# Mamba block with AdaLN and a binarized FFN on eight cores: VectorE's operands moved to the banks, pair tiles state by state, norms on ScalarE

## The diff under test

- VectorE's operations between two SBUF operands get one of them from the banks: dt stays in the bank in which the projection left it (VectorE clips it there in place), and dtu and the suffix sums read it there. The suffix sum of the pair becomes two scans of 512, and a zero column takes the place of the second operand. ScalarE copies the own chunk's dt to SBUF for its decays.
- The pair drives that VectorE makes are those of states 0, 1, 8 and 9, both halves (8 of 32, as before). For them TensorE spreads B of both chunks into two adjacent banks by a product with a selection matrix, and the DMA of those B blocks is left out. VectorE makes 2 drives of the first stage (4 before) and none of the third (1 before); the others are GpSimd's.
- Pair tiles run state by state: half 0 and half 1 of state 0, then of state 1, and so on. B blocks come free in that order.
- The multiply and the reduction to one number are one tensor_tensor_reduce instead of a scalar_tensor_tensor with an accumulator, and it takes the state so far as its initial value, so that its result in the pair stage is the carry.
- The normalisation of chunks 2 and 3 (8 operations 128x128) goes from VectorE to ScalarE, with a shift that GpSimd works out. The three last columns of a chunk for the next one's convolution come from the transposed bank.
- The gates of the output and of the FFN are folded in the banks; their places among the tiles, and those of the projections' parts, are moved.

```diff
-PE_SPREAD = 2
+HEAD_SPREAD = 2
...
-DVE_DRIVES = ((0, 1, 14, 31), (2, 4, 6, 12, 14, 20, 22, 30), (11,))
-AHEAD = (2, 1, 2)
+PE_BLOCKS = (0, 4)
+PE_STATES = tuple(k * PER_BLOCK + j for k in PE_BLOCKS for j in range(PER_BLOCK))
+AHEAD = 2
...
+def half_state(ph, i):
+    if ph == 1:
+        return i % HALF, i // HALF
+    return divmod(i, NSTATE)
+def column(ph, i):
+    half, n = half_state(ph, i)
+    return half * NSTATE + n
 def dve_drives(ph, i):
-    return i in DVE_DRIVES[ph]
+    if ph == 0:
+        return i < HEAD_SPREAD
+    return ph == 1 and half_state(ph, i)[1] in PE_STATES
...
+for i_ in range(TILES):
+    if dve_drives(1, i_):
+        DVE_AT.setdefault(divmod(TILES + i_ - AHEAD, TILES), []).append((1, i_))
...
+        dt_own = log_t[:, OWN % 2, :, :]
...
+        stage_ps = ctx.enter_context(nc.psum_tensor("stage_ps", [P, 2, CH], F32))
+        bank_a, bank_b = bank("a")[:], bank("b")[:]
+        bank_y, bank_c = stage_ps[:, 0, :], stage_ps[:, 1, :]
...
-        bc_sb = sb("bc_sb", [2 * NSTATE, 2, CH])
+        bc_sb = sb("bc_sb", [2 * NSTATE, NCH, CH])
...
+            if dve_drives(ph, i):
+                eng.wait_ge(S["b_pair"], PE_STATES.index(n) + 1)
+                eng.tensor_tensor(whole, dtu[:, first:first + n_chunks, half, :], stage_ps[:], ALU.mult
+                                  ).then_inc(done, 1)
+                return
+            eng.wait_ge(b_full[n // PER_BLOCK], b_loads(n // PER_BLOCK, first + n_chunks - 1))
...
             for k in range(BLOCKS):
                 wait_b_used(k, 0)
-                spread(2, k, 0, b_place(2), b_full)
-                if k + BLOCKS // 2 < BLOCKS:
-                    spread(1, k + BLOCKS // 2, 0, b_place(1), b_full)
+                if k not in PE_BLOCKS:
+                    spread(2, k, 0, b_place(2), b_full)
...
+            def normalise(c):
+                act.wait_ge(S["ln1_shift"], 2 * (c - 1))
+                for t in range(TT):
+                    act.activation(xn[:, c, t, :], x_in[:, c, t, :], ACT.Identity, scale=rs1[:, c, t:t + 1],
+                                   bias=shift1[:, c, t:t + 1]).then_inc(S["norm_act"], 1)
+            def keep_own_dt(half):
+                act.wait_ge(S["dtu_done"], HALF * OWN + half + 1)
+                act.activation(dt_own[:, half, :], dt_banks[OWN][half], ACT.Copy).then_inc(S["own_dt"], 1)
...
+                        act.wait_ge(S["suffix_done"], HALF * 2)
+                        for half in range(HALF):
+                            states = slice(half * NSTATE, (half + 1) * NSTATE)
+                            last = act.activation(bank_b[:, states], a_c[:, states], ACT.Exp,
+                                                  scale=dt_pair[:, half, 0:1])
+                        last.then_inc(S["span_done"], 1)
...
+                dve.scalar_tensor_tensor(dt_banks[c][half], log_t[:, c % 2, half, :], SOFT_TOP,
+                                         dt_banks[c][half], ALU.min, ALU.max).then_inc(S["dt_done"], 1)
...
+            def suffix_scan(whole, c, half, first, initial, done):
+                dve.wait_ge(S["dt_done"], HALF * c + half + 1)
+                dve.tensor_tensor_scan(whole[:, half, first:first + CH][:, ::-1], dt_banks[c][half][:, ::-1],
+                                       zero[:].to_broadcast([P, CH]), initial, ALU.add, ALU.add).then_inc(done, 1)
             def suffix_sums(ph, half):
-                last, whole = (0, dt_first) if ph == 0 else (OWN - 1, dt_pair)
-                dve.wait_ge(S["dtu_done"], HALF * last + half + 1)
-                back = whole[:, half, 0:PHASES[ph][1] * CH][:, ::-1]
-                dve.tensor_tensor_scan(back, back, back, 0.0, ALU.add, ALU.max).then_inc(S["suffix_done"], 1)
+                if ph == 0:
+                    suffix_scan(dt_first, 0, half, 0, 0.0, S["suffix_done"])
+                    return
+                suffix_scan(dt_pair, 2, half, CH, 0.0, S["suffix_part"])
+                dve.wait_ge(S["suffix_part"], half + 1)
+                suffix_scan(dt_pair, 1, half, 0, dt_pair[:, half, CH:CH + 1], S["suffix_done"])
...
-                dve.scalar_tensor_tensor(da, da, 1.0, drive[:, q % RING, 0:PHASES[ph][1] * CH], ALU.mult, ALU.mult,
-                                         accum_out=part[:, ph, i:i + 1]).then_inc(S["scan_done"], 1)
-            def old_states(half):
-                states = slice(half * NSTATE, (half + 1) * NSTATE)
-                dve.wait_ge(S["span_done"], half + 1)
-                dve.tensor_tensor(span_decay[:, states], span_decay[:, states], part[:, 0, states], ALU.mult
-                                  ).then_inc(S["old_done"], 1)
-            def carry_states(half):
-                states = slice(half * NSTATE, (half + 1) * NSTATE)
-                dve.wait_ge(S["scan_done"], TILES + (half + 1) * NSTATE)
-                dve.wait_ge(S["old_done"], half + 1)
-                dve.tensor_tensor(carry[:, states], span_decay[:, states], part[:, 1, states], ALU.add
-                                  ).then_inc(S["carry_done"], 1)
+                col = column(ph, i)
+                initial, result = (0.0, part) if ph == 0 else (old[:, col:col + 1], carry)
+                dve.tensor_tensor_reduce(da, da, drive[:, q % RING, 0:PHASES[ph][1] * CH], 1.0, initial, ALU.mult,
+                                         ALU.add, result[:, col:col + 1]).then_inc(S["scan_done"], 1)
+            def old_states():
+                dve.wait_ge(S["span_done"], 1)
+                dve.wait_ge(S["scan_done"], TILES)
+                dve.tensor_tensor(old[:], bank_b[:, 0:TILES], part[:], ALU.mult).then_inc(S["old_done"], 1)
+                dve.wait_ge(S["old_done"], 1)
...
-                        if i == NORM_AT[c]:
-                            normalise(1, x_tile(c), mv1[:, c], rs1[:, c], xn[:, c], c)
-                        if i == H_AT[c]:
-                            front_h(c)
-                            front_halo(c)
...
+            def fold_gates():
+                gate = bank_a[:, 0:2 * DM].rearrange("p (k d) -> p k d", k=2)
                 dve.wait_ge(S["g_sign"], 1)
-                dve.tensor_scalar(gate_sign[:], gate_sign[:], -1.0, None, ALU.add).then_inc(S["g_sign"], 1)
-                dve.wait_ge(S["g_sign"], 2)
                 dve.wait_ge(S["g_abs"], 1)
-                dve.scalar_tensor_tensor(gate[:], gate_abs[:], 0.25, gate_sign[:], ALU.max, ALU.mult
-                                         ).then_inc(S["gate_r"], 1)
-            def setup_epilogue():
+                dve.scalar_tensor_tensor(gate, gate, 0.5, gate_sign[:], ALU.max, ALU.mult).then_inc(S["gate_r"], 1)
                 dve.wait_ge(S["gate_r"], 1)
                 dve.wait_ge(S["ld_ffn"], 64)
-                dve.tensor_tensor(wout_ga[:], wout[:], gate[:, 0, :].unsqueeze(1).to_broadcast([P, HALF, DM]), ALU.mult)
-                dve.tensor_tensor(b2_gb[:], b2_row[:], gate[0:1, 1, :], ALU.mult)
+                dve.tensor_tensor(wout_ga[:], wout[:], gate[:, 0:1, :].to_broadcast([P, HALF, DM]), ALU.mult)
+                dve.tensor_tensor(b2_gb[:], b2_row[:], bank_a[0:1, DM:2 * DM], ALU.mult).then_inc(S["gate_used"], 1)
...
+            for j in range(1, len(PE_BLOCKS)):
+                at = PE_BLOCKS[j] * PER_BLOCK
+                dve.tensor_copy(pick[:, j * PER_BLOCK:(j + 1) * PER_BLOCK, :],
+                                ident[0:2 * NSTATE, at:at + PER_BLOCK].unsqueeze(2).to_broadcast(
+                                    [2 * NSTATE, PER_BLOCK, P])).then_inc(S["pick_r"], 1)
             dve.wait_ge(S["a_exp"], 1)
             dve.tensor_scalar(a_c[:], a_c[:], -1.0, None, ALU.mult).then_inc(S["a_ready"], 1)
+            for half in range(HALF):
+                last = dve.tensor_scalar(diag_d[:, half, :], ident[:], d_c[:, half:half + 1], None, ALU.mult)
+            last.then_inc(S["diag_r"], 1)
...
+            def spread_pair(j):
+                pe.wait_ge(S["pick_r"], j // PER_BLOCK + 1)
+                if j == 0:
+                    pe.wait_ge(S["suffix_done"], HALF * 2)
+                    pe.wait_ge(S["bc_evac"], OWN)
+                else:
+                    pe.wait_ge(S["drive_dve"], HEAD_SPREAD + HALF * j)
+                for c in (1, 2):
+                    last = pe.matmul(stage_ps[:, c - 1, :], pick[:, j, :], bc_sb[:, c, :], start=True, stop=True)
+                last.then_inc(S["b_pair"], 1)
...
+            spread_pair(0)
             transposes(OWN)
+            spread_pair(1)
+            pe.wait_ge(S["old_done"], 1)
             in_x(OWN)
             in_z()
             proj_bc(OWN)
+            spread_pair(2)
             proj_dt(OWN, 0)
+            spread_pair(3)
             proj_dt(OWN, 1)
```

More of the change, by code:

```diff
@@ L98, with block_end, b_loads @@
 BY_POOL = [q + 1 - n for q, n in enumerate(BY_DVE)]
+def block_end(ph, k):
+    last = (k + 1) * PER_BLOCK - 1
+    return ph * TILES + (last * HALF + HALF - 1 if ph == 1 else (HALF - 1) * NSTATE + last)
+def b_loads(k, chunk):
```

(39 more changed lines are left out.)

217 lines of the change are left out of this document (108 added, 109 removed).

## The program it belongs to

```python
h = layernorm(x) * (1 + ca) + sa
xz = h @ W_in.T; xi, z = split(xz)                    # 2048 tokens x 256 channels each
u = silu(causal depthwise conv4(xi) + conv_b)
Bmat, Cmat = split(u @ W_x.T)                         # 16 states each
dt = softplus(u @ W_dt.T + b_dt)
A = -exp(A_log)
# for each channel d and state n, over time t:
s[t] = exp(dt[t] * A) * s[t-1] + dt[t] * u[t] * Bmat[t, n]
y[t] = sum_n s[t, n] * Cmat[t, n]  + D * u[t]
x = x + ga * ((y * silu(z)) @ W_out.T)
h = layernorm(x) * (1 + cb) + sb
out = x + gb * (gelu(h @ (alpha1 * sign(w1)).T + b1) @ (alpha2 * sign(w2)).T + b2)
# ga, gb: sign(g) * max(|g|, 0.25); sa, ca, ga, sb, cb, gb = silu(c) @ wmod
```

## The kernel as it stood

| | us |
|---|---|
| median of 3 | 234.74 |
| lowest and highest | 234.69, 235.07 |
| the profiled execution | 234.36 |
| span on its slowest core (of 8: 225.8 to 232.1) | 232.1 |
| busy in the span: VectorE | 201.7 (87%) |
| GpSimd | 142.8 (62%) |
| TensorE | 146.5 (63%) |
| ScalarE | 115.5 (50%) |

### Profiler output for the unedited kernel

How to read it: one execution, slowest core, us unless ns; L and a number is a source line. 1 busy time by engine, 2 the same in 40 slices (tenths; PEclk the granted TensorE clock), 3 DMA queues, 4 the chain that set the end, 5 groups by cost and what they waited for, 6 DMA issues and landing times.

```text
span 232.1 us, 1632 instructions; the slowest of 8 cores (225.8 to 232.1 us)
## 1 busy us (share of the span) xinstructions
PE 146.5 (63%) x346; PEld 59.4 (26%) x346; DVE 201.7 (87%) x328; ACT 115.5 (50%) x156; POOL 142.8 (62%) x100
## 2 busy tenths in 40 slices
PE   8799998369989600968300090005757675998895
PEld 3243343103234200123200060001111121433574
DVE  2567889995689999999999999999999999999520
ACT  2406370775973257875657611874333343433181
POOL 1006089789872499999966946895854776580000
PEclk9859999955999955575555557555997999799999
DMA  5870697003249995000081519970000000000001
GB/s 107 232 209 16 118 314 292 0 3 109 84 128 216 336 394 205 0 0 11 18 278 66 180 21 250 351 261 24 0 0 3 0 0 0 0 0 1 0 0 48
DMA packets 16814, 24.81 MB, mean 107 GB/s; under 512 B 2210, under 2 KB 5924, under 8 KB 16804
## 3 DMA queue, kind: packets, MB, share of 16 engines
q1 hardware_dynamic: 16804, 24.71, 35.5%
HBM read 24.18 MB, written 0.52 MB: 106 GB/s over the span
## 4 chain that ended last, share of the span: by engine, by line
DVE 39%; issue 20%; PE 19%; POOL 9%; DMA 5%; ACT 4%; SPq 2%; DVEq 0%; POOLq 0%
DVE da_ps L655 9%; POOL drive L262 9%; DVE drive L262 9%; DVE da_ps L630 9%; DMA brep<-bc_scratch 3%; DVE dtu L614 3%; PE a L846 2%; DVE span_decay L637 2%; DMA keep_c<-in_keep 2%; DVE drive L664 2%; PE a L888 2%; PE b L879 2%; ACT da_ps L451 1%; PE y L859 1%; PE da_ps L1020 1%
## 5 line engine op out<-in xcount | busy, mean ns | idle before, releaser
L262 POOL TENSOR_TENSOR drive<-dtu,brep 128x512 f32<-128x512 f32 (+1 forms) x83 | 138.0, 1687 | 47.4 <-DVE da_ps L630 22.2
L630 DVE SCALAR_TENSOR_TENSOR da_ps<-da_ps,drive 128x512 f32<-128x512 f32 (+1 forms) x64 | 60.0, 970 | 5.6 <-ACT da_ps L451 4.5
L451 ACT ACTIVATE da_ps<-dt_pair,a_c 128x1024 f32<-128x1024 f32 x32 | 35.5, 1114 | 29.6 <-DVE da_ps L630 28.9
L655 DVE TENSOR_TENSOR_SCAN da_ps<-da_ps,carry,drive 128x512 f32<-128x512 f32 x32 | 40.7, 1272 | 0.0
L902 PE MATMUL y<-drive,ident 128*128 128x512 f32 x32 | 20.8, 759 | 29.0 <-DVE drive L664 29.0
L451 ACT ACTIVATE da_ps<-dt_own,a_c 128x512 f32<-128x512 f32 x32 | 21.9, 690 | 33.1 <-DVE drive L664 33.0
L451 ACT ACTIVATE da_ps<-dt_first,a_c 128x512 f32<-128x512 f32 x32 | 20.7, 679 | 18.9 <-DVE da_ps L630 15.3
L262 DVE TENSOR_TENSOR drive<-dtu,brep 128x1024 f32<-128x1024 f32 (+1 forms) x11 | 23.0, 2092 | 0.0
L902 PE MATMUL c<-drive,ident 128*128 128x512 f32 x32 | 18.5, 677 | 5.2 <-DVE drive L664 5.2
L664 DVE TENSOR_TENSOR drive<-da_ps,brep 128x512 f32<-128x512 f32 x32 | 21.3, 667 | 0.0
L888 PE MATMUL a<-u,wx 128*32 128x512 f32 x8 | 7.2, 1060 | 20.2 <-ACT u L400 20.2
(11 more groups left out here) (188 smaller groups left out, 231.0 us busy)
## 6 DMA issues: line engine op xcount, KB each, us to landing
brep<-bc_scratch SPq DMA_DIRECT2D x40, 512.0 KB, 9.1
x_in<-in_x SPq DMA_DIRECT2D x4, 256.0 KB, 5.2
convw<-in_convw_t SPq DMA_DIRECT2D x1, 512.0 KB, 5.9
w<-in_w_t SPq DMA_DIRECT2D x2, 256.0 KB
win<-in_win_t SPq DMA_DIRECT2D x1, 256.0 KB, 4.6
wdt<-in_wdt_t SPq DMA_DIRECT2D x1, 256.0 KB, 3.5
wmod_sb<-in_wmod SPq DMA_DIRECT2D x1, 256.0 KB, 8.3
bc_scratch<-bc_sb SPq DMA_DIRECT2D x4, 64.0 KB, 1.6
```

The lines of the kernel that those rows point to most:

```text
L262: eng.tensor_tensor(drive[:, q % RING, 0:n_chunks * CH].rearrange("p (c t) -> p c t", c=n_chunks), dtu[:, first:first + n_chunks, half, :] ...
L451: act.activation(decay_place(ph, i).rearrange("p c t -> p (c t)"), decay_time(ph, half), ACT.Exp, scale=a_c[:, i:i + 1]).then_inc(S["da_re ...
L630: dve.scalar_tensor_tensor(da, da, 1.0, drive[:, q % RING, 0:PHASES[ph][1] * CH], ALU.mult, ALU.mult, accum_out=part[:, ph, i:i + 1]).then ...
L655: dve.tensor_tensor_scan(da, da, drive[:, q % RING, 0:CH], carry[:, i:i + 1], ALU.mult, ALU.add).then_inc(S["scan_done"], 1)
```

## Forecast, written ahead of the run

The prediction took GpSimd, at 63 us, to become the limit of the pair stage; savings of 14.4 there, 2 in the first stage and 1.5 in the last scan stage took 234.7 to 216.7 us, forecast as 217, 80% range 210 to 226.

## On the chip

The edit saved 4.1% of the run time.

The kernel after takes 224.95 us (median of 4; 224.61 to 227.6) against 234.91 us before, measured beside it: a ratio of 0.9594, 95% interval 0.9502 to 0.9686. The profiled execution took 224.61 us, its slowest core spans 222.8 us (all eight: 219.6 to 222.8).

What follows compares the result with a forecast made beforehand.

Steps and rivals of the forecast that it cites:

- VectorE limits the pair stage, and part of its busy time is holding up: Middle stage, 78.4 us: VectorE, busy 78.25 us, sets the time, partly through mutual hold-up with GpSimd; its work falls to 55.
- The drives fall from 2.29 to about 1.23 us: Pair stage: VectorE's 8 drives take about 1.23 us instead of 2.29 each, so 8.5 us go.
- GpSimd becomes the limit with 63 us and the stage takes 64: Pair stage: GpSimd's 24 tiles of at most 2.62 us set its length; with one tile at the end, 14.4 us saved.
- The read of the accumulator goes, 4.4 us: Pair stage: VectorE no longer reads the accumulator after its 32 reductions, 0.137 us each, 4.4 us in all.
- Some 10 us of small operations are holding up: Pair stage: of VectorE's other 16 us, mostly held-up products and small operations, 6 us remain.
- First stage 2 us, own stage 1.5 us: First stage: 2 us saved, as projections set its end; last scan stage: one drive leaves VectorE, about 1.5 us.
- The other side, a fused reduction as slow as a scan, 252 us: Pair stage: the reduction takes 2.54 us per tile, VectorE 97 us, 19 more; about 252 us in all; slower given 0.07.

## Afterwards

### Why the prediction was right in its direction and had too large a gain

The forecast was 217 us, between 210 and 226; the kernel took 224.95 us against 234.91. The range held the time by 1 us; the gain was 10 us and not 18.

**The main cause of the 10 us** is that VectorE's operations that had all their operands in SBUF (products for dtu, suffix sums, and small ones on gates and old states) now have one in the banks and no longer wait for GpSimd's tiles; that saves 13 to 16 us, of which the spreads of B on TensorE, which the same move needs for the pair drives, take back 7 to 8. Undoing the moves group by group tells what each is worth, in lengths of the first and the pair stage together, on the median core. Small operations on gates and old states: 7.0 us (with everything else in SBUF, their going back lengthened the stages from 119.0 to 126.0) and 4.9 us (with everything else in the banks, 118.0 to 122.9). dt, dtu and suffix sums: 8.0 to 8.7 us. VectorE's pair drives: minus 7.0 to 7.7 us, a loss, for the spreads on TensorE that they need. With all three groups back in SBUF the kernel took 0.99 of the time of before (0.985 to 0.995), so that reduction, order, norms and new places together are worth about 1%. The 8.0 us of dt are counted in the new places, though: these products and sums took VectorE 18.7 us before, 13.4 after and 23.8 with dt alone put back, so in part they cancel what the new places would have cost. The Trainium skill, "SBUF — State Buffer", section "Who interferes with whom", says that a VectorE instruction with two SBUF inputs contends with a GpSimd instruction that reads SBUF, and one with at most one such input, outside the two-port modes, does not. The traces agree: with the small operations alone put back in SBUF a product of 128x256 took 2.45 us beside a running 128x1024 tile of GpSimd, and 0.42 with one operand in the banks, and GpSimd's own tile went from 2.62 us before to 2.35 after.

**VectorE limits the pair stage, and part of its busy time is holding up.** Right. It was busy for 72.75 of 72.9 us from the first pair reduction, and is busy for 52.2 now; I had said 55. That this is near is partly luck: three of the eight drives, 3.7 us, moved ahead of the stretch.

**The drives fall from 2.29 to about 1.23 us.** They fell to 1.22. The step that failed is that nothing was charged for B in the banks. A spread of both chunks took TensorE 3.75 us at the granted clock of 0.5 (1.2 GHz), after 8.0 us without work ahead of the first, and 1.98 us at full clock (2.4 GHz); VectorE waited 7.5 us for spreads, and the fourth spread stood ahead of a projection for which ScalarE then waited 9.3 us. With the drives back on SBUF operands and the spreads gone the kernel took 219.5 us (ratio 0.9244), 7.7 us less in the two stages, and with the spreads kept and that projection moved ahead of the fourth the pair stage was 5.2 us shorter. The 7.7 us are the size of the missing gain.

**GpSimd becomes the limit with 63 us and the stage takes 64.** Wrong for this kernel, where GpSimd is busy for 55.6 of 67.9 us and waits 14 us for VectorE's reductions; right for the one without spreads, where it is busy for 60.4 of 63.0 us. I took the larger of two busy times for the length of a stage; but ScalarE's one wait of 9.3 us left VectorE idle for 4.6 us and GpSimd for 4.7. The 64 us were also set against a stretch of 78.4 us that began 5.5 us before the first pair reduction: against the pair stage proper, 72.9 us, they would have saved 8.9 us and not 14.4, and what stood in those 5.5 us dropped out of the forecast.

**The read of the accumulator goes, 4.4 us.** Wrong twice: the fused reduction has its own second instruction of 0.141 us, and there was little to save, as VectorE's next instruction often starts while the accumulator is read (both at 115.39 us in the kernel before). The reduction itself takes 1.288 us instead of 1.234, 32 x 0.054 = 1.7 us more.

**Some 10 us of small operations are holding up.** Right, and the best step: span decays, sign, b2's and wout's products took 10.6 us in the pair stage before and 0.9 after. Put back in SBUF alone, they and the other small operations cost 4.5 us of the pair stage.

**First stage 2 us, own stage 1.5 us.** Measured 1.0 (2.8 on the slowest core) and 1.1. That the first stage ends by TensorE's projections was only half of it: dt, dtu and the suffix sums follow them in the same chain. With these in SBUF the first stage was 59.8 us instead of 51.4. One reason that so little shows is that three pair drives, 3.7 us, and VectorE's waits for two spreads, 4.8 us, now come ahead of the first pair reduction; with the spreads gone the first stage was 2.9 us shorter.

**The other side, a fused reduction as slow as a scan, 252 us.** Did not come: 1.288 us against the 2.54 of that case. (Its own terms, 19 us more in the stage and 3.5 less elsewhere, give 250 us.)

Open: how the rest of the change divides among reduction, norms and places, which was not tried one by one, beyond the order of the tiles (about 2 us in its favour, measured without the spreads and not clear of the noise).

### What to carry to other kernels

Look for tiny VectorE operations between SBUF tensors beside a busy GpSimd: each can cost a whole tile of GpSimd (here 16 columns, 2.30 us), and one operand in a bank that is free anyway cured it here (0.18 us). If the operand has to be brought to the bank by TensorE, price the trip at the clock that TensorE has there, and ask what stands behind it in TensorE's in-order queue; here it cost about as much as dt's move gave. And when no engine fills a stage, the length is not the largest busy time: add up the waits of the engine that feeds the others.

### What was not expected of the hardware

A VectorE product with two SBUF operands did not get its turn after the GpSimd tile that ran, but in one case only after four of them in a row: 5.23 us beside four tiles of 4.95 us together, where the same product took 0.75 us with dt in the bank. The tensor_tensor_reduce is two instructions on the chip, 1.288 + 0.141 us for 128x1024 and 0.706 + 0.140 us for 128x512, no faster than the scalar_tensor_tensor with its accumulator (1.234 + 0.137, 0.707 + 0.137).
